# Turning the routed activation: from four TensorE transpositions and a PSUM copy to sixteen VectorE transpositions in SBUF

## The chip, the cores and the metric

The kernel runs on one core of a Trainium2 chip. The metric is the device time of one execution in microseconds (us); the time before is the median of three executions. One more execution was recorded by the profiler, and all rows below come from it.

## What is computed

The input x has 1250 rows of 768. Two attention layers over a graph of 21250 edges and two row norms come first. They are not touched by the change and take the first 1925 us or so. The last part is a feed-forward layer with 16 experts. Each row picks four of them, and for each picked expert it adds

```python
up = silu(xt @ Wu[e] + bu[e])        # 768 -> 512
gt = xt @ Wg[e] + bg[e]              # 768 -> 512
act = up * gt * w_full[:, e]         # one weight for each row and expert
y  += act @ Wd[e] + w_full[:, e] * bd[e]   # 512 -> 768
```

All of it is in fp32. The change is in the step between `act` and the product with `Wd`.

## The kernel before

The (row, expert) pairs are sorted by expert and cut into tiles of 128 pairs of one expert each. In this run there are 46 such tiles, worked on by `routed_experts`. The five engines run programs of their own that meet in semaphores. `in_pairs` writes each engine's program as `first()`, a loop over pairs of `step`s with buffer numbers k = 1 and 0, and `last()`. In the step of tile n:

- TensorE runs `gate` (6 products of 128x128 by 128x512 into `psG[k]`), then `turn_act` of tile n-1 (lines 2560 to 2566: it waits for `act_made` and issues four 128x128 transpositions of `aa`, the activation, into the first bank of `psX`), then `up` (6 products into `psU[k]`). It waits until VectorE has copied the turned activation out of `psX` (`actT_made`), and then runs `turn_x` of tile n+1 (6 transpositions of the gathered rows into `psX`, line 2533) and `down` of tile n-1 (8 products of 128x128 by 128x384 into `psY`, line 2577). `down` waits for `actT_made` and for `y_taken`. A product in fp32 shows as two MATMULs in the trace, so that gate and up have 12 each and down has 16.
- VectorE runs `take_act` of tile n-1 (line 2670: the copy from `psX` into `aT`, 128x512), then `add_biases` of tile n (lines 2653 and 2656, out of `psG` and `psU`), `multiply` of tile n (line 2663, which writes `aa`), and `add_y` of tile n-1 (line 2678, out of `psY`). `add_y` raises `y_taken`.
- ScalarE runs the silu of tile n (line 2621, between `add_biases` and `multiply`) and then `take_x` of tile n+1 (lines 2614 and 2615, out of `psX` into `xT`), for which `gate` of tile n+1 waits.
- GpSimd gathers the rows of later tiles into `xe` (line 2477) and adds finished tiles to the table of sums in HBM (line 2494).
- SyncE loads the weights of the run after next into one of three slots (`load_expert`, lines 2412 and 2416). A run is the tiles of one expert.

`xT`, `aa`, `aT`, `y`, `psG` and `psU` have two buffers each. `last()` has no next tile to work on: on TensorE it runs gate and up of the last tile, down of the tile before it, and then turn_act and down of the last tile. On VectorE it runs `add_y` of the last tile but one and then `take_act` of the last tile.

Of the kernel before, what the change touches and what calls it, by code (L numbers as in the profile page):

```python
# [7 lines left out]
P = 128  # L8
# [1684 lines left out]
KH = HID // P  # L1693
# [706 lines left out]
            work.dve(dve)  # L2400


def load_expert(sp, K, A, n):

    e = sp.value_load(K.tile_expert[0:1, bass.ds(n, 1)], min_val=0, max_val=NE - 1)
    slot = sp.value_load(K.run_slot[0:1, bass.ds(n, 1)], min_val=0, max_val=SLOTS - 1)  # L2406
    loads = sp.value_load(K.run_loads[0:1, bass.ds(n, 1)], min_val=LOADS, max_val=LOADS * TM)  # L2407

    sp.wait_ge(K.weights_in, loads)
    sp.nop(nofuse=True)  # L2410
    for dram, at, n, w in MATRICES:
        sp.dma_start(K.W[:, bass.ds(slot, 1), at:at + n * w].rearrange("p s (k n) -> p (s k) n", n=w),  # L2412
                     A["L0_ffn_" + dram][bass.ds(e, 1)].rearrange("e (k p) n -> p (e k) n", p=P))\
          .then_inc(K.weights_in, 16)
    for name, at, w in BIASES:
        sp.dma_start(K.W[:, bass.ds(slot, 1), BR + at:BR + at + w].rearrange("p s n -> p (s n)"),  # L2416
                     A["L0_ffn_" + name][bass.ds(e, 1), :].broadcast_to([P, w])).then_inc(K.weights_in, 16)


def routed_experts(nc, K, A):  # L2420


    C = 2
    with ExitStack() as ctx:
# [3 lines left out]
        def sb(n, shape, dt):  # L2428
            return ctx.enter_context(nc.sbuf_tensor(f"routed_{n}", shape, dt))
        W, weights_in, x_in, xe = K.W, K.weights_in, K.rows_in, K.xe  # L2430
        y_out = [sem(f"y_out{k}") for k in range(2)]
        x_turned, xT_made, up_made, silu_made, act_made, act_turned, actT_made, y_made, y_taken = (
            sem("x_turned"), sem("xT_made"), sem("up_made"), sem("silu_made"), sem("act_made"), sem("act_turned"),
            sem("actT_made"), sem("y_made"), sem("y_taken"))
        index_set, place_set, y_free = sem("index_set"), sem("place_set"), sem("y_free")
        ix = [sb(f"ix{k}", [P, 1], I32) for k in range(2)]
# [89 lines left out]
        @block.tensor  # L2526
        def _(pe):
            def turn_x(n, k, it):

                pe.wait_ge(x_in[k], 16 * it + 16)  # L2530
                pe.nop(nofuse=True)
                for c in range(KC):
                    last = pe.transpose(psX[:, c // 4, (c % 4) * P:(c % 4 + 1) * P], xe[:, k, c * P:(c + 1) * P],  # L2533
                                        K.ident[:, :])
                last.then_inc(x_turned, 1)

            def slot_of(n):
                return pe.value_load(K.run_slot[0:1, bass.ds(n, 1)], min_val=0, max_val=SLOTS - 1)

            def product(ps, at, k, s):  # L2540
                for c in range(KC):
                    last = pe.matmul(ps[:, :], xT[:, k, c, :], W[:, bass.ds(s, 1), at + c * HID:at + (c + 1) * HID],  # L2542
                                     start=(c == 0), stop=(c == KC - 1))
                return last

            def gate(n, k, it):

                pe.wait_ge(xT_made, n + 1)
                pe.wait_ge(act_made, n - 1 + C)
                loads = pe.value_load(K.run_loads[0:1, bass.ds(n, 1)], min_val=LOADS, max_val=LOADS * TM)  # L2550
                pe.wait_ge(weights_in, loads + LOADS)
                pe.nop(nofuse=True)
                s = slot_of(n)
                product(psG[k], WG, k, s).then_inc(gate_made, 1)
                return s

            def up(n, k, s):
                product(psU[k], WU, k, s).then_inc(up_made, 1)

            def turn_act(n, k):  # L2560

                pe.wait_ge(act_made, n + 1 + C)
                pe.nop(nofuse=True)
                for c in range(KH):
                    last = pe.transpose(psX[:, 0, c * P:(c + 1) * P], aa[:, k, c * P:(c + 1) * P], K.ident[:, :])  # L2565
                last.then_inc(act_turned, 1)

            def down(n, k):
                s = slot_of(n)

                pe.wait_ge(actT_made, n + 1)
                pe.wait_ge(y_taken, n + 1)
                pe.nop(nofuse=True)
                for a in range(2):
                    for c in range(KH):
                        cols = WD + c * DM + a * HALF
                        last = pe.matmul(psY[:, a, 0:HALF], aT[:, k, c, :], W[:, bass.ds(s, 1), cols:cols + HALF],  # L2577
                                         start=(c == 0), stop=(c == KH - 1))
                last.then_inc(y_made, 1)

            def first():
                turn_x(0, 0, 0)
                up(0, 0, gate(0, 0, 0))
                turn_x(1, 1, 0)

            def step(n, k, it):
                s = gate(n, k, it)
                turn_act(n - 1, 1 - k)
                up(n, k, s)

                pe.wait_ge(actT_made, n)
                pe.nop(nofuse=True)
                turn_x(n + 1, 1 - k, it + (1 if k else 0))
                down(n - 1, 1 - k)

            def last(turn):
                n = 2 * turn + 1
                s = gate(n, 1, turn)
                turn_act(n - 1, 0)
                up(n, 1, s)  # L2600
                down(n - 1, 0)
                turn_act(n, 1)
                down(n, 1)
            in_pairs(pe, first, step, last)

        @block.scalar
# [29 lines left out]
        @block.vector  # L2636
        def _(dve):

            dve.sem_inc(x_turned, C)
            dve.sem_inc(act_made, C)  # L2640
            dve.sem_inc(y_made, C)
            def slot_of(n):
                return dve.value_load(K.run_slot[0:1, bass.ds(n, 1)], min_val=0, max_val=SLOTS - 1)  # L2643

            def bias(s, at, w):
                return W[:, bass.ds(s, 1), BR + at:BR + at + w].rearrange("p s n -> p (s n)")

            def add_biases(n, k):

                s = slot_of(n)  # L2650
                dve.wait_ge(gate_made, n + 1)
                dve.nop(nofuse=True)
                dve.tensor_tensor(gg[:, k, :], psG[k][:, :], bias(s, HID, HID), ALU.add).then_inc(gated, 1)
                dve.wait_ge(up_made, n + 1)
                dve.nop(nofuse=True)
                dve.tensor_tensor(su[:, k, :], psU[k][:, :], bias(s, 0, HID), ALU.add).then_inc(biased, 1)  # L2656

            def multiply(n, k):
                dve.wait_ge(gated, n + 1)
                dve.nop(nofuse=True)  # L2660
                dve.wait_ge(silu_made, n + 1)
                dve.nop(nofuse=True)
                dve.scalar_tensor_tensor(out=aa[:, k, :], in0=gg[:, k, :], in1=su[:, k, :],
                                         scalar=K.pairs[:, bass.ds(n, 1), 1].bitcast(F32),
                                         op0=ALU.mult, op1=ALU.mult).then_inc(act_made, 1)

            def take_act(n, k):
                dve.wait_ge(act_turned, n + 1)
                dve.nop(nofuse=True)
                dve.tensor_copy(aT[:, k, :, :].rearrange("p c n -> p (c n)"), psX[:, 0, :]).then_inc(actT_made, 1)  # L2670

            def add_y(n, k, it):

                dve.wait_ge(y_made, n + 1 + C)
                dve.nop(nofuse=True)
                dve.wait_ge(y_free, n - 1 + C)
                dve.nop(nofuse=True)
                dve.scalar_tensor_tensor(out=y[:, k, :].rearrange("p (a n) -> p a n", a=2),  # L2678
                                         in0=bias(slot_of(n), 2 * HID, DM).rearrange("p (a n) -> p a n", a=2),
                                         scalar=K.pairs[:, bass.ds(n, 1), 1].bitcast(F32),  # L2680
                                         in1=psY[:, :, 0:HALF], op0=ALU.mult, op1=ALU.add).then_inc(y_taken, 1)

            def first():
                add_biases(0, 0)
                multiply(0, 0)

            def step(n, k, it):
                take_act(n - 1, 1 - k)
                add_biases(n, k)
                multiply(n, k)  # L2690
                add_y(n - 1, 1 - k, it if k else it - 1)

            def last(turn):
                take_act(2 * turn, 0)
                add_biases(2 * turn + 1, 1)
                multiply(2 * turn + 1, 1)
                add_y(2 * turn, 0, turn)
                take_act(2 * turn + 1, 1)
                add_y(2 * turn + 1, 1, turn)
            in_pairs(dve, first, step, last)  # L2700
# [84 lines left out]
```

## Time and profile before

| what | value |
|---|---|
| median of 3 executions | 2744.27 us (2743.79 to 2746.21) |
| the profiled execution, its own time | 2744.51 us |
| its span, first to last instruction | 2742.8 us |
| busy over the whole span | TensorE 2429.5 us (89%), VectorE 1798.1 (66%), ScalarE 1256.3 (46%), GpSimd 997.4 (36%) |
| mean granted TensorE clock | 0.950 of full speed |

The span is 1.7 us shorter than the execution's own time. The busy shares are means over stages with different limits. The part in question runs from about 1929 us to 2728 us of the span.

### The profile page before, as it was taken

The numbers are of one execution on the slowest core, as the hardware profiler recorded it, in microseconds if no ns is written. First come the engines' busy times: TensorE is split into PE (matmuls) and PEld (weight loads), VectorE is DVE, ScalarE is ACT, GpSimd is POOL, SyncE is SP. The second block draws the span as 40 slices with busy tenths as digits, with TensorE's granted clock in tenths as the row PEclk, the third lists the DMA queues.
The fourth block names the chain that finished last, engine by engine and source line by source line (L and its number), as shares of the span: only waits on it lengthen the run. The fifth ranks groups of instructions, "written<-read, shape, count | busy, mean of one in ns | idle before, by whom it ended". The sixth has DMA issues, their size and how long they took to land. (4 is left out here: it accounts for less than half of the span.)

```text
span 2742.8 us, 50937 instructions
## 1 busy us (share of the span) xinstructions
PE 2429.5 (89%) x9260; PEld 1405.8 (51%) x9261; DVE 1798.1 (66%) x7091; ACT 1256.3 (46%) x4239; POOL 997.4 (36%) x1367
## 2 busy tenths in 40 slices
PE   4997999929997997999929994998799999999995
PEld 2554555515554664555515553886355555555552
DVE  4886999959997977999959997767122222222221
ACT  1005999928885206999928885620000000000000
POOL 0104666527774104666537773210111111111110
PEclk9999999959998999999959997999899999999997
DMA  4006888819885006888748884212732462334223
GB/s 155 22 24 202 264 265 265 263 56 307 303 308 192 28 25 214 267 265 264 245 155 303 301 305 142 63 47 106 243 91 46 131 218 46 71 103 128 46 49 76
DMA packets 137625, 452.84 MB, mean 165 GB/s; under 512 B 20849, under 2 KB 44818, under 8 KB 137470
## 3 DMA queue, kind: packets, MB, share of 16 engines
q0 software_dynamic: 69664, 328.90, 38.2%
q1 hardware_dynamic: 67890, 123.14, 13.8%
q8 instruction: 27, 0.44, 0.1%
q14 instruction: 44, 0.36, 0.0%
HBM read 417.66 MB, written 38.30 MB: 166 GB/s over the span
## 5 line engine op out<-in xcount | busy, mean ns | idle before, releaser
L1047 PE MATMUL lg_ps<-hd_parts,lg_ohT 128*128 x2208 | 438.5, 329 | 48.9 <-ACT lg_ohT L1095 27.2
L949 POOL DMA_INDIRECT lg_hse<-hs_table,src_columns x368 | 352.9, 959 | 328.3 <-POOLq L806 123.2
L1147 DVE CUSTOM_DVE_ANT_0 lg_tt<-lg_tt,lg_arow 128x96 f32<-128x96 f32 x2208 | 408.0, 245 | 0.0
L1047 PEld LDWEIGHTS lg_ps<-hd_parts,lg_ohT 128*128 128x128 bf16 x2208 | 208.6, 97 | 307.9 <-issue 190.5
L2621 ACT ACTIVATE h<-h 128x512 f32<-128x512 f32 x46 | 28.9, 629 | 707.0 <-DVE h L2656 707.0
L1051 PE MATMUL lg_ps<-lg_hse,ident 128*128 128x388 f32 x736 | 300.6, 490 | 0.0
L2542 PE MATMUL routed_psG<-expert_weights,h 128*128 x552 | 250.9, 605 | 12.2 <-issue 12.2
L1312 PE MATMUL ag_ps<-expert_weights 128*128 128x388 f32 x736 | 242.1, 492 | 12.9 <-ACT expert_weights L1327 12.7
L1312 PE MATMUL ag_ps<-ag_msg,ag_oh 128*128 128x388 f32 x736 | 242.5, 493 | 11.7 <-DVE ag_msg L1354 11.7
L2577 PE MATMUL routed_psY<-expert_weights,h 128*128 x736 | 246.8, 489 | 2.5 <-DVE h L2670 2.5
L2542 PE MATMUL routed_psU<-expert_weights,h 128*128 x552 | 244.5, 592 | 0.0
L1327 ACT ACTIVATE expert_weights<-expert_weights,logits 128x96 f32<-128x96 f32 x736 | 205.5, 361 | 49.2 <-DMA expert_weights<-hs_table,src_columns 42.4
L1327 ACT ACTIVATE ag_msg<-ag_hse,logits 128x96 f32<-128x96 f32 x736 | 205.2, 361 | 48.1 <-DMA ag_hse<-hs_table,src_columns 43.0
L2486 POOL COPY routed_iy<-pairs 128x1 int32 (+1 forms) x46 | 8.3, 181 | 569.2 <-DVE h L2678 569.2
L949 POOL DMA_INDIRECT expert_weights<-hs_table,src_columns x184 | 183.9, 999 | 86.5 <-issue 54.9
L949 POOL DMA_INDIRECT ag_hse<-hs_table,src_columns x184 | 182.6, 993 | 86.2 <-issue 55.6
L1312 PEld LDWEIGHTS ag_ps<-expert_weights 128*128 128x128 f32 x736 | 140.3, 191 | 114.5 <-issue 16.4
L1312 PEld LDWEIGHTS ag_ps<-ag_msg,ag_oh 128*128 128x128 f32 x736 | 141.0, 192 | 112.9 <-issue 14.2
L1077 ACT ACTIVATE lg_tt<-lg_tt 128x96 f32<-128x96 f32 x736 | 196.8, 276 | 1.1 <-DVE lg_tt L1144 1.1
L1133 DVE TENSOR_TENSOR lg_tt<-lg_ps,lg_hse 128x776 f32<-128x776 f32 x184 | 175.3, 953 | 18.8 <-PE lg_ps L1047 18.8
L2577 PEld LDWEIGHTS routed_psY<-expert_weights,h 128*128 128x128 f32 x736 | 137.1, 191 | 89.5 <-issue 5.0
L2542 PEld LDWEIGHTS routed_psG<-expert_weights,h 128*128 128x128 f32 x552 | 107.0, 194 | 138.7 <-issue 127.3
(415 smaller groups left out, 3939.9 us busy)
## 6 DMA issues: line engine op xcount, KB each, us to landing
lg_dstrow<-sorted_dst SPq DMA_DIRECT2D x184, 128.0 KB, 4.9
expert_weights<-in_L_ffn_Wu_dram SPq DMA_DIRECT2D x9, 1536.0 KB, 10.9
expert_weights<-in_L_ffn_Wg_dram SPq DMA_DIRECT2D x9, 1536.0 KB, 14.4
expert_weights<-in_L_ffn_Wd_dram SPq DMA_DIRECT2D x9, 1536.0 KB, 17.2
lg_hse<-hs_table,src_columns POOLq DMA_INDIRECT x368, 5.2
xn_table<-expert_weights SPq DMA_DIRECT2D x11, 384.0 KB, 4.1
hs_table<-proj_row SPq DMA_DIRECT2D x10, 388.0 KB, 2.3
hs_table<-mid_row SPq DMA_DIRECT2D x10, 388.0 KB, 2.4
```

What stands on the lines that cost most here:

```text
L949: self.pool.indirect_dma_start(self.hse[:, k, j, :], None, self.K.hs_tab, bass.IndirectOffsetOnAxis(ap=self.K.srccol[:, 2 * n + j:2 * n + ...
L1047: last = pe.matmul(ps[q][j][:, a, 0:HW], ohT[:, k % ONEHOT_SLOTS, j * P:(j + 1) * P], K.hdp[:, bass.ds(b, 1), part_, a * HW:(a + 1) * HW], ...
L1051: last = pe.matmul(ps[q][j][:, a, 0:HW], K.ident[:, :], hse[:, k, j, a * HW:(a + 1) * HW], start=False, stop=True)
L1077: last = act.activation(half, half, ACT.Copy, accum_out=part[:, k, H + h:H + h + 1])
L1133: dve.tensor_tensor(tt[:, k, 0, :, :], ps[k % 2][0][:, :, 0:HW], hse[:, k, 0, :].rearrange("p (a n) -> p a n", a=2), ALU.add).then_inc(sum ...
L1147: last = dve.tensor_tensor_reduce(out=t4[:, x // HH, cols], in0=t4[:, x // HH, cols], in1=arow[:, x // HH % 2, cols], scale=1.0, scalar=0. ...
L1312: last = pe.matmul(ps[k][:, a, 0:HW], oh[:, k, j, :], msg[:, k, j, a * HW:(a + 1) * HW], start=(j == 0), stop=(j == 1))
L1327: last = act.activation(msg[:, k, 1, at:at + HD], hse[:, k, 1, at:at + HD], ACT.Copy, scale=K.lg[:, bass.ds(n, 1), H + h:H + h + 1].rearra ...
L2486: pool.tensor_copy(iy[k][:, :], K.pairs[:, bass.ds(n, 1), 0]).then_inc(place_set, 1)
L2542: last = pe.matmul(ps[:, :], xT[:, k, c, :], W[:, bass.ds(s, 1), at + c * HID:at + (c + 1) * HID], start=(c == 0), stop=(c == KC - 1))
L2577: last = pe.matmul(psY[:, a, 0:HALF], aT[:, k, c, :], W[:, bass.ds(s, 1), cols:cols + HALF], start=(c == 0), stop=(c == KH - 1))
L2621: act.activation(su[:, k, :], su[:, k, :], ACT.Silu).then_inc(silu_made, 1)
```

## The change

`turn_act` goes from TensorE's program, with its semaphore `act_turned`. TensorE's wait for `actT_made` ahead of `turn_x` goes too, since the turned activation no longer passes through `psX`. `take_act` on VectorE now waits for `act_made` of its own tile. It then issues sixteen transpositions for each tile: for each group of 32 tokens and each group of 32 of the 128 lanes of a chunk, it reads 32 partitions by 4 chunks by 32 columns of `aa`, and writes 32 partitions by 4 chunks by 32 tokens of `aT`. Only the last of the sixteen raises `actT_made`.

```diff
+SQUARE = 32
...
-            def turn_act(n, k):
-
-                pe.wait_ge(act_made, n + 1 + C)
-                pe.nop(nofuse=True)
-                for c in range(KH):
-                    last = pe.transpose(psX[:, 0, c * P:(c + 1) * P], aa[:, k, c * P:(c + 1) * P], K.ident[:, :])
-                last.then_inc(act_turned, 1)
...
             def step(n, k, it):
                 s = gate(n, k, it)
-                turn_act(n - 1, 1 - k)
                 up(n, k, s)
-
-                pe.wait_ge(actT_made, n)
-                pe.nop(nofuse=True)
                 turn_x(n + 1, 1 - k, it + (1 if k else 0))
                 down(n - 1, 1 - k)
...
             def last(turn):
                 n = 2 * turn + 1
                 s = gate(n, 1, turn)
-                turn_act(n - 1, 0)
                 up(n, 1, s)
                 down(n - 1, 0)
-                turn_act(n, 1)
                 down(n, 1)
...
             def take_act(n, k):
-                dve.wait_ge(act_turned, n + 1)
+                dve.wait_ge(act_made, n + 1 + C)
                 dve.nop(nofuse=True)
-                dve.tensor_copy(aT[:, k, :, :].rearrange("p c n -> p (c n)"), psX[:, 0, :]).then_inc(actT_made, 1)
+                for q in range(P // SQUARE):
+                    tokens = slice(q * SQUARE, (q + 1) * SQUARE)
+                    for r in range(P // SQUARE):
+                        units = slice(r * SQUARE, (r + 1) * SQUARE)
+                        last = dve.transpose(aT[units, k, :, tokens],
+                                             aa[tokens, k, :].rearrange("p (c u) -> p c u", c=KH)[:, :, units])
+                last.then_inc(actT_made, 1)
```

## Rows read from the trace of the kernel before

**Rows 1.** Chain of waits, 1900 us to the end, its shares by line.

```profile
by line: PE routed_psY L2577 28.4%; PE routed_psG L2542 28.1%; PE routed_psU L2542 27.5%; PE routed_psX L2533 3.4%; PE routed_psX L2565 2.3%; DMA expert_weights<-in_L_ffn_bd_dram 1.3%; issue 1.1%; SPq L2416 0.6%; SPq L2412 0.2%; POOL token_
```

**Rows 2.** Windows: length, busy time and instructions by engine, clock, DMA share, GB/s.

```profile
1966.40:2683.80 717.40, 717.40 (x2169) 372.93 (x2167) 166.36 (x217) 61.07 (x132) 127.34 (x170) 1.00 0.37 97
```

**Rows 3.** Timeline of one tile: start, duration, engine, line, instruction, [idle <-releaser].

```profile
2302.85 5.31 PE L2542 MATMUL routed_psG<-expert_weights,h 128*128 x12
...
2304.12 1.01 DVE L2678 SCALAR_TENSOR_TENSOR h<-expert_weights,pairs,routed_psY 128x768 f32<-128x768 f32 x1 [4.35 <-issue]
...
2308.00 0.60 PE L2565 MATMUL routed_psX<-ident,h 128*128 128x128 f32 x4
...
2308.43 5.32 PE L2542 MATMUL routed_psU<-expert_weights,h 128*128 x12
...
2308.70 0.69 DVE L2670 COPY h<-routed_psX 128x512 f32<-128x512 f32 x1 [3.57 <-PE routed_psX L2565]
2308.87 1.00 POOL L2477 DMA_INDIRECT pen_last<-xn_table,routed_ix x1 [0.76 <-POOL routed_ix L2474]
...
2310.48 0.69 DVE L2653 TENSOR_TENSOR h<-routed_psG,expert_weights 128x512 f32<-128x512 f32 x1 [1.09 <-issue]
...
2313.59 0.82 PE L2533 MATMUL routed_psX<-ident,pen_last 128*128 128x128 f32 x6
...
2313.96 0.69 DVE L2656 TENSOR_TENSOR h<-routed_psU,expert_weights 128x512 f32<-128x512 f32 x1 [2.79 <-PE routed_psU L2542]
...
2314.24 5.33 PE L2577 MATMUL routed_psY<-expert_weights,h 128*128 x16
2314.75 0.63 ACT L2621 ACTIVATE h<-h 128x512 f32<-128x512 f32 x1 [15.18 <-DVE h L2656]
...
2315.59 0.75 DVE L2663 SCALAR_TENSOR_TENSOR h<-h,pairs 128x512 f32<-128x512 f32 x1 [0.93 <-ACT h L2621]
2315.76 0.38 ACT L2615 ACTIVATE h<-routed_psX 128x256 f32<-128x256 f32 x1
...
2319.41 5.31 PE L2542 MATMUL routed_psG<-expert_weights,h 128*128 x12
```

**Rows 4.** All transpositions of line 2565: duration min/median/max in ns, first and last start.

```profile
L2565 PE MATMUL routed_psX<-ident,h x184: 272/273/273, 1960.3 to 2705.2; 128*128 128x128 f32 x184
```

**Rows 5.** VectorE instruction groups by shape: busy us, mean ns of one | idle.

```profile
L905 DVE TENSOR_TENSOR proj_prod<-proj_row,proj_arow 128x768 f32<-128x768 f32 x20 | 19.1, 957 | 0.7
...
L2316 DVE TENSOR_TENSOR head_lane_oh<-head_lanef,iota_free 128x512 f32<-128x512 f32 x10 | 6.9, 692 | 0.3
...
L756 DVE TENSOR_TENSOR pen_carry<-tables_whole,tables_link 8x192 f32<-8x192 f32 x2 | 0.7, 345 | 0.1
```

**Rows 6.** Timeline of VectorE in the first attention layer: start, duration.

```profile
300.20 0.24 DVE L1147 CUSTOM_DVE_ANT_0 lg_tt<-lg_tt,lg_arow 128x96 f32<-128x96 f32 x1
300.38 0.07 DVE L1147 DVE_READ_ACCUMULATOR2_ANT lg_part<- 128x1 f32 x1
300.38 0.24 DVE L1147 CUSTOM_DVE_ANT_0 lg_tt<-lg_tt,lg_arow 128x96 f32<-128x96 f32 x1
```

**Rows 7.** Timeline of the first tiles, TensorE's gate after a wait.

```profile
1945.55 0.82 PE L2533 MATMUL routed_psX<-ident,pen_last 128*128 128x128 f32 x6
...
1952.52 7.96 PE L2542 MATMUL routed_psG<-expert_weights,h 128*128 x12 [6.15 <-issue]
```

**Rows 8.** Timeline of the end: the last two tiles.

```profile
2699.74 5.32 PE L2577 MATMUL routed_psY<-expert_weights,h 128*128 x16
...
2704.90 0.60 PE L2565 MATMUL routed_psX<-ident,h 128*128 128x128 f32 x4
2706.17 1.01 DVE L2678 SCALAR_TENSOR_TENSOR h<-expert_weights,pairs,routed_psY 128x768 f32<-128x768 f32 x1 [3.68 <-issue]
2707.10 0.68 DVE L2670 COPY h<-routed_psX 128x512 f32<-128x512 f32 x1
...
2708.05 7.12 PE L2577 MATMUL routed_psY<-expert_weights,h 128*128 x16 [2.55 <-DVE h L2670]
```

More of the change, by code:

```diff
@@ L2431, in routed_experts @@
         y_out = [sem(f"y_out{k}") for k in range(2)]
-        x_turned, xT_made, up_made, silu_made, act_made, act_turned, actT_made, y_made, y_taken = (
-            sem("x_turned"), sem("xT_made"), sem("up_made"), sem("silu_made"), sem("act_made"), sem("act_turned"),
+        x_turned, xT_made, up_made, silu_made, act_made, actT_made, y_made, y_taken = (
+            sem("x_turned"), sem("xT_made"), sem("up_made"), sem("silu_made"), sem("act_made"),
             sem("actT_made"), sem("y_made"), sem("y_taken"))
```

## The prediction

> **What bounds the kernel now.** I read the busy slices of the page first: in the last quarter TensorE is at nine tenths or more while VectorE is at two. The chain of waits over this part says the same by line: TensorE's products and transpositions hold nearly all of it, the four transpositions of line 2565 among them with 2.3% of 843 us, which is 19.4 us, and no line of VectorE is among those with 0.2% or more [rows 1]. The window from the first full tile to the last one in the loop shows TensorE busy for all of its 717.40 us at a granted clock of 1.00, the 2.4 GHz level [rows 2]. "Busy" can hide pipelined ends, so I take starts from the timeline of one tile [rows 3]. Gate starts at 2302.85, the four transpositions at 2308.00, up at 2308.43, turn_x at 2313.59, down at 2314.24, the next gate at 2319.41. These are pieces of 5.15, 0.43, 5.16, 0.65 and 5.17 us, and a tile of 16.56 us without a hole. The routed part is bound by TensorE's own work, tile after tile; what else runs must only arrive in time.
>
> **The change, removed from TensorE.** The four transpositions show 273 ns each [rows 4], but they overlap, and from the start of the first to the start of up they take 0.43 us. This is the number that counts, since the twelve MATMULs of up start right behind. There are 184 of them, so 46 tiles [rows 4]. In 45 of them they stand in the full stream of a step: 45 x 0.43 = 19.35 us come off. The 46th stands at the end and is counted there. The removed wait for actT_made ahead of turn_x costs nothing today: turn_x starts 5.16 us after up, which is what twelve MATMULs take.
>
> **Added to VectorE.** The copy of line 2670 (0.69 us) goes, and sixteen transpositions of 32 partitions by 128 elements come. No DVE transposition is in this trace, so its price t (start to start) is bounded by the nearest rows. From 957 ns for 768 elements and 692 for 512 [rows 5] an element costs 1.04 ns, and 128 elements would take 692 - 384 x 1.04 = 293 ns. Few partitions are not cheaper: 8x192 takes 345 ns [rows 5], where the same line gives 359. Below lies the pace of independent small instructions: 96 elements start every 0.18 us though each lasts 0.24 [rows 6]. Above, four cycles for an element in place of one would be 0.69 us, the row of 512 elements. I take t = 0.29, since an element for each step is the form of every plain row, and the range keeps 0.18 and 0.69. The sixteen then take 4.64 us.
>
> The skill has a rule that chooses between 0.18 and 0.29: the Trainium skill, "VectorE: DVE Perf Modes", section "Two Vector instructions with no wait between them", says that an instruction whose output starts in another group of 32 partitions than the last output did is held until the earlier ones are finished. Here every transposition writes another group than the one before, so by it they don't overlap. The rows with the pace of 0.18 all write from partition 0, so the trace neither shows nor denies it. By the overlap the end would be 16 x 0.11 = 1.8 us shorter than I say, and nothing else would move.
>
> **Is it covered?** Take T as the start of gate. Today add_y ends at T + 2.28, and VectorE then idles for 3.57 us until the transpositions arrive at T + 5.85 [rows 3]. The new take_act waits only for the product that VectorE itself wrote in the step before, at 2316.34 of a tile that started at 2302.85, so it starts at T + 2.28 and ends at T + 6.92. Who waits for that? Down of tile n-1 starts at T + 10.96 in the new order (5.15 + 5.16 + 0.65). At the end of the trace down starts 0.27 us after the copy ends (2707.78 to 2708.05, [rows 8]), so VectorE must be done at T + 10.69. Slack: 3.77 us. Behind take_act on VectorE the bias of gate waits. It came 1.09 us after the copy [rows 3] and would run from T + 8.01 to T + 8.70. The bias of up can't start before T + 10.68 in the new order (11.11 today, less 0.43), so it isn't late, nor are silu, take_x and multiply behind it. take_x ends at T + 13.29 today, 12.86 then, and the next gate comes at T + 16.13. GpSimd's two DMA issues now run beside busy VectorE time. Its gather at T + 6.02 serves the turn_x of the next step, 21 us on, so a delay of a few us there costs nothing; SyncE's queue is moved past nothing. The cover is gone when t passes 8.41 / 16 = 0.526 us.
>
> **The end.** In last() nothing is left to cover the sixteen. Call D = 2704.90 the end of down of the last tile but one [rows 8]. Today the copy starts at D + 2.20, right behind add_y, and the last down starts at D + 3.15. Then the last transposition ends at D + 2.20 + 4.64 = 6.84, and down starts at D + 7.11: 3.96 us later. TensorE's idle time grows from 2.55 to 7.1 us, and the clock pays for that. After 2.55 us of idle the last down took 7.12 us, against 5.32 at full clock, 1.8 us more [rows 8]. After 6.15 us of idle a gate took 7.96 in place of 5.31, 2.65 more [rows 7, 3]. I take the second, as the nearer idle time: 0.9 us are added. Bounds: nothing, and a whole down at the 1.2 GHz level, 5.17 - 1.8 = 3.4 us. The end costs 3.96 + 0.9 = 4.9 us.
>
> **Sum.** -19.35 + 4.9 = -14.5 us. The profiled execution took 2744.51 us, so 2730.0 us. It stands 0.24 us above the median of 2744.27, which is within the spread of the runs, and I leave it. A difference under 0.2% (5.5 us) can't be told from no change here.
>
> **Rivals.**
> (a) VectorE becomes the bound. If a transposition costs over 0.526 us, down waits for actT_made in every tile. Each 0.1 us above costs 1.6 us in each of 45 tiles, 72 us. The gain is eaten at about t = 0.54. With four cycles for an element (0.69 us) a tile loses 16 x (0.69 - 0.526) = 2.6 us and wins 0.43, so 45 x 2.2 = 99 us are lost, and the end grows by 11.0 - 0.7 + 3 = 13 us: 2744.5 + 99 + 13, about 2857 us. For it: nothing in the trace prices this instruction, and its output jumps between partitions and columns. Against it: every other form in the trace goes at 1.04 ns an element or faster. Chance 0.10. A rule of the skill speaks this way: the same page advises TensorE for a 128x128 transposition and VectorE only for one within 32x32. Yet its section "The three transpose paths" gives 311 ns for VectorE over 128x128 in bf16; as an estimate for each of the sixteen this would give 0.3 us more at the end than my sum. No run here shows it yet.
> (b) The seam isn't closed. If the first weight load of up can't hide behind the last product of gate as the transposition's does now, or the waits left in place cost a little in each tile, some 0.1 to 0.25 us of the 0.43 stay. Then the gain is 45 x 0.2 = 9 less the end's 4.9, about 4 us: 2740 us, no measurable change. Against it: at the seams from turn_x to down and from down to gate, where the stationary operand changes too, the pace holds (5.17 us for 16). Chance 0.04.
> (c) Covered in the loop, but dearer at the end: t between 0.35 and 0.526 by contention with GpSimd, or by a fixed cost of such an instruction. The loop still wins 19.35, the end costs up to 2.20 + 8.4 + 0.27 - 3.15 = 7.7 and up to 3.4 for the clock: 2736 us at most. Chance 0.14.
> The forecast itself (t from 0.18 to 0.35, 2727 to 2732 us) has 0.72.
>
> **How the numbers follow.** Low: t = 0.18 makes the end 1.8 us shorter, and without the clock term 0.9 more: 2727.3, so 2727. High: the far end of (c), 2736, and 1 us for the spread of the runs: 2737. This holds the forecast and (c), and leaves out (a) and (b). Faster by over 0.2%: 0.72 + 0.14 = 0.86. Within: 0.04. Slower: 0.10.
>
> **What the profile would show.** In the timeline of a tile: gate, up, turn_x and down without a hole, 16.13 us from gate to gate; sixteen transpositions behind add_y at T + 2.28, done near T + 6.9; then the bias of gate, with idle time ahead of the bias of up as now. No row of TensorE waiting for VectorE in the loop. At the end one idle time of about 7 us ahead of the last down, and that down at 7 to 8 us. It would be wrong if a transposition lasts over 0.5 us, if the tile stays near 16.5 us, or if the waits of TensorE name the lines of take_act in each tile.

## The result, and the profile after

| | before | changed |
|---|---|---|
| median of 5 executions | 2744.87 us | 2731.70 us (2729.73 to 2733.95) |
| ratio to before, with its 95% interval | | 0.9949 (0.9938 to 0.9961) |
| span of the profiled execution | 2742.8 us | 2728.4 us |
| VectorE busy | 1798.1 us | 1985.2 us |
| TensorE busy | 2429.5 us | 2414.1 us |

By the medians the kernel became 13.2 us faster; the ratio says 0.5%. The forecast was 14.5 us. The spans of the two profiled executions differ by 14.4 us.

The timeline of one tile of the changed kernel answers to [rows 3]. Its columns are start, duration, engine, line and instruction.

```profile
2310.42 5.31 PE L2545 MATMUL routed_psG<-expert_weights,h 128*128 x12
2311.48 1.01 DVE L2673 SCALAR_TENSOR_TENSOR h<-expert_weights,pairs,routed_psY 128x768 f32<-128x768 f32 x1 [4.13 <-PE routed_psY L2572]
2312.41 5.04 DVE L2663 STREAM_TRANSPOSE h<-h 32x128 f32<-32x128 f32 x16
...
2315.57 5.31 PE L2545 MATMUL routed_psU<-expert_weights,h 128*128 x12
...
2317.56 0.69 DVE L2642 TENSOR_TENSOR h<-routed_psG,expert_weights 128x512 f32<-128x512 f32 x1
2320.72 0.82 PE L2536 MATMUL routed_psX<-ident,pen_last 128*128 128x128 f32 x6
2321.09 0.69 DVE L2645 TENSOR_TENSOR h<-routed_psU,expert_weights 128x512 f32<-128x512 f32 x1 [2.83 <-PE routed_psU L2545]
2321.37 5.33 PE L2572 MATMUL routed_psY<-expert_weights,h 128*128 x16
...
2326.54 5.31 PE L2545 MATMUL routed_psG<-expert_weights,h 128*128 x12
2327.80 1.01 DVE L2673 SCALAR_TENSOR_TENSOR h<-expert_weights,pairs,routed_psY 128x768 f32<-128x768 f32 x1 [4.34 <-issue]
2328.73 5.04 DVE L2663 STREAM_TRANSPOSE h<-h 32x128 f32<-32x128 f32 x16
```

From gate to gate it is 16.12 us, where it was 16.56. Up now starts 5.15 us after gate, with no seam between them. The sixteen transpositions stand behind add_y, take 5.04 us and end 3.9 us before down starts. VectorE still idles 2.83 us ahead of the bias of up, as it did before.

The group of the transpositions, by line, with the busy time, the mean of one in ns and the idle time before them:

```profile
L2663 DVE STREAM_TRANSPOSE h<-h 32x128 f32<-32x128 f32 x736 | 222.4, 302 | 16.6 <-issue 7.1
```

One takes 302 ns. The distance from start to start is (5.04 - 0.30) / 15 = 0.316 us, which is t.

The end of the changed kernel, which answers to [rows 8]:

```profile
2680.39 5.32 PE L2572 MATMUL routed_psY<-expert_weights,h 128*128 x16
...
2686.82 1.01 DVE L2673 SCALAR_TENSOR_TENSOR h<-expert_weights,pairs,routed_psY 128x768 f32<-128x768 f32 x1 [3.69 <-issue]
2687.75 5.04 DVE L2663 STREAM_TRANSPOSE h<-h 32x128 f32<-32x128 f32 x16
...
2693.05 8.39 PE L2572 MATMUL routed_psY<-expert_weights,h 128*128 x16 [7.34 <-DVE h L2663]
```

Down of the last tile but one ends at D = 2680.39 + 5.16 = 2685.55. The last down starts at D + 7.50 (D + 3.15 before) and takes 8.39 us (7.12 before). Of all TensorE's instructions in the loop and behind it, this is the only one for which the waits name VectorE. The list of TensorE's waits from 1950 us on is complete with three rows (waiting instruction, what it waited for, us in total, times, longest):

```profile
PE routed_psY L2572 <- DVE h L2663: 7.3, 1, 7.3
PE routed_psG L2545 <- DMA expert_weights<-in_L_ffn_bd_dram: 6.5, 1, 6.5
PE routed_psG L2545 <- issue: 3.1, 1, 3.1
```

**Where the time went.** D lies 2704.90 - 2685.55 = 19.35 us earlier than before. Then 4.35 us are lost up to the start of the last down and 1.27 in it. The copy of the result to the output, issued at 2728.76 before and 2714.49 now, gives back 0.5 us of its own. The sum is -19.35 + 5.6 - 0.5 = -14.3 us.

That D moved by just the number of the forecast, to the hundredth, is chance. From the gate of tile 2 to the gate of tile 44 there are 42 tiles. The first two rows are from before, the last two from the changed kernel:

```profile
1971.71 5.31 PE L2542 MATMUL routed_psG<-expert_weights,h 128*128 x12
2667.09 5.31 PE L2542 MATMUL routed_psG<-expert_weights,h 128*128 x12
```
```profile
1971.95 5.31 PE L2545 MATMUL routed_psG<-expert_weights,h 128*128 x12
2648.89 5.31 PE L2545 MATMUL routed_psG<-expert_weights,h 128*128 x12
```

That is 695.38 and 676.94 us, or 16.557 and 16.118 us a tile: 0.439 us each, 18.4 us in the 42. The first tiles and the last step won another 1.5 us up to D. Against this the gate of tile 1 started 0.63 us later in the changed kernel (1953.15 against 1952.52), which leaves 19.35. From one trace to another that start moves by more than this: in the traces of this document it lies between 1951.9 and 1955.2 us.

### The profile page after: what moved, and what is told of

Read it like the earlier page. It is cut to its first block and busy times, and to the rows that moved or that the text cites. A ratio compares the mean times of both kernels' runs of the same rounds, so it can differ in the third digit from the quotient of the medians.

```text
span 2728.4 us, 51122 instructions
## 1 busy us (share of the span) xinstructions
PE 2414.1 (88%) x9076; PEld 1390.0 (51%) x9077; DVE 1985.2 (73%) x7781; ACT 1256.6 (46%) x4239; POOL 999.7 (37%) x1367
## 5 line engine op out<-in xcount | busy, mean ns | idle before, releaser
L2663 DVE STREAM_TRANSPOSE h<-h 32x128 f32<-32x128 f32 x736 | 222.4, 302 | 16.6 <-issue 7.1
L2673 DVE SCALAR_TENSOR_TENSOR h<-expert_weights,pairs,routed_psY 128x768 f32<-128x768 f32 x46 | 46.6, 1014 | 200.4 <-PE routed_psY L2572 100.5
## 6 DMA issues: line engine op xcount, KB each, us to landing
expert_weights<-in_L_ffn_Wg_dram SPq DMA_DIRECT2D x9, 1536.0 KB, 14.4
```

The source lines that it names most:

```text
L2663: last = dve.transpose(aT[units, k, :, tokens], aa[tokens, k, :].rearrange("p (c u) -> p c u", c=KH)[:, :, units])
```

## The experiments

The theory: the loop wins the time that four instructions take in TensorE's stream, as long as the sixteen stay under the cover of gate, up and turn_x; the end loses, by a late start of the last down and by a lower clock in it. All times are medians where nothing else is said. The kernels of this section ran in three batches, beside which the kernel before had medians between 2744.8 and 2745.6 us. The 2731.7 us of the changed kernel, with which I compare, come from the result above, where the kernel before had 2744.87. Differences of under 1 us between the kernels mean nothing.

**The gain in the loop: four dummy transpositions put back.**

```diff
+            def turn_nothing():
+                for c in range(KH):
+                    pe.transpose(psX[:, 0, c * P:(c + 1) * P], K.ident[:, :], K.ident[:, :])
...
                 s = gate(n, k, it)
+                turn_nothing()
                 up(n, k, s)
```

> The changed kernel, with four TensorE transpositions of the identity put back between gate and up, which nobody reads and nobody waits for. Theory: the gain in the loop is the time of these four instructions in TensorE's stream, 0.43 us in each of 45 tiles, so the kernel is 19.3 us slower than the changed one: 2751 us, and a tile takes 16.55 us. Rival: part of the gain came from the two waits that went (for act_made ahead of the transpositions, for actT_made ahead of turn_x); then a tile stays below 16.5 us and the time below 2745 us.

Measured: 2749.40 us (10 runs, ratio to before 1.0014, 1.0004 to 1.0023). Its timeline, two gates with the seam between gate and up:

```profile
2303.20 5.31 PE L2545 MATMUL routed_psG<-expert_weights,h 128*128 x12
2308.36 0.60 PE L2565 MATMUL routed_psX<-ident 128*128 128x128 f32 x4
2308.79 5.32 PE L2545 MATMUL routed_psU<-expert_weights,h 128*128 x12
...
2319.76 5.31 PE L2545 MATMUL routed_psG<-expert_weights,h 128*128 x12
```

The tile is back at 16.56 us, with nobody waiting for the four. The two waits that the change removed were worth nothing in the loop: from the gate of tile 2 to that of tile 44 this kernel takes the 695.38 us of the kernel before. The time is 17.7 us up in place of 19.3, and two things are in the difference of 1.6 us. The call stands in `step` and not in `last()`, so the dummies run in 44 tiles and not in 45, which is 0.4 us. And the last down took 7.09 us here in place of 8.39 (see the clock, below), which is 1.3.

**The slack: 24 and 32 transpositions for each tile.** Both kernels add the extra ones ahead of the sixteen, into a spare buffer: for q in (0, 1) and for q in (0, 1, 2, 3).

```diff
+                for q in (0, 1):
...
+                        dve.transpose(spare[units, :, tokens],
+                                      aa[tokens, k, :].rearrange("p (c u) -> p c u", c=KH)[:, :, units])
```

> The changed kernel, with eight further VectorE transpositions a tile into a spare buffer, ahead of the sixteen: 24 x 0.315 = 7.6 us. Theory: under the 8.4 us of slack, so the loop stays at 16.12 us a tile, and only the end grows by 2.5 us and up to 0.5 for the clock: 2734.5 us. Rival: VectorE is already close to being the bound (the next to be late is the bias of gate or GpSimd's issues), and each tile grows by tenths of a us: 2740 us or more.

> The changed kernel, with sixteen further VectorE transpositions a tile into a spare buffer, ahead of the sixteen: 32 x 0.315 = 10.1 us. Theory: that is over the 8.4 to 8.7 us of slack by 1.4 us. Down waits for actT_made in each of 45 tiles, a tile takes 17.5 us, and the end grows by 5 us and up to 1.5 for the clock: 2731.7 + 62 + 6 = 2800 us. Rival: down is not what is late next (the work can slide into the next tile), then the loop stays at 16.12 us and the time at 2738 us.

Measured: 2735.11 us with 24 and 2810.09 us (ratio to before 1.0236, 1.0219 to 1.0253) with 32. The tile with 24 takes 16.12 us, as without the extra ones. Only in the last step does the first of the two downs wait for VectorE, 0.59 us. The forecast of the slack had not looked at that place. VectorE starts its transpositions there 4.8 us after the gate and not 2.0 to 2.2, behind 6.13 us of idle time for which the trace names no wait, and there is no turn_x (0.65 us) ahead of down. TensorE's waits for VectorE with 24, the last down's 10.2 us among them:

```profile
PE routed_psY L2573 <- DVE h L2670: 10.8, 2, 10.2
```

The tile with 32, from its timeline:

```profile
2309.62 5.31 PE L2546 MATMUL routed_psG<-expert_weights,h 128*128 x12
...
2311.62 5.04 DVE L2664 STREAM_TRANSPOSE h<-h 32x128 f32<-32x128 f32 x16
...
2316.68 5.05 DVE L2670 STREAM_TRANSPOSE h<-h 32x128 f32<-32x128 f32 x16
2319.93 0.82 PE L2537 MATMUL routed_psX<-ident,pen_last 128*128 128x128 f32 x6
2321.76 0.69 DVE L2643 TENSOR_TENSOR h<-routed_psG,expert_weights 128x512 f32<-128x512 f32 x1
2321.99 5.42 PE L2573 MATMUL routed_psY<-expert_weights,h 128*128 x16 [1.24 <-DVE h L2670]
...
2327.24 5.31 PE L2546 MATMUL routed_psG<-expert_weights,h 128*128 x12
...
2339.82 5.42 PE L2573 MATMUL routed_psY<-expert_weights,h 128*128 x16 [1.46 <-DVE h L2670]
```

and its waits of TensorE:

```profile
PE routed_psY L2573 <- DVE h L2670: 73.6, 45, 12.4
```

The last transposition ends at 2321.73 and down starts 0.26 us later. What is late next is down, as the slack said: in 43 tiles of the loop with 1.24 to 1.73 us of idle time, and for both downs of the last step. The tiles come in two lengths by turns, 17.62 us (the one shown) and mostly 17.82, since take_act starts by turns at T + 2.0 and T + 2.2. Their mean is 17.75 us, where I expected 17.5.

The step from 24 to 32 lies between 7.6 and 10.1 us of VectorE time, on both sides of the 8.4 us that the prediction gave. The size of the delay says it closer: down starts at T + 12.37 in the tile shown, where it starts at T + 10.95 without the extra ones. So 10.11 us of transpositions are 1.42 too long, and the cover is 8.7 us in this tile and 8.5 in the other kind.

The total is 8 to 10 us above the expected one. The spans differ by 80.0 us, and the starts assign nearly all of them: 0.85 us by a later gate of tile 2, 68.65 in the 42 tiles up to the gate of tile 44 (745.59 against 676.94 us), 2.7 from there to the last gate, and 7.3 from the last gate to the last down. What the expectation had too small is the tile, by 0.25 us, and the last step.

**The end, put back as it was.** The last tile is turned by TensorE into psX and copied, as in the kernel before.

```diff
                 down(n - 1, 0)
+                turn_act(n, 1)
                 down(n, 1)
...
                 add_y(2 * turn, 0, turn)
-                take_act(2 * turn + 1, 1)
+                copy_act(1)
```

> The changed kernel, with only the last tile turned as before (four TensorE transpositions and the copy out of PSUM). Theory: the loop keeps its 16.12 us a tile, and the end goes back to 3.15 us from the end of the last down but one to the start of the last down, and to 7.1 us for that down, in place of 7.50 and 8.39. So 5.6 us less than the changed kernel: 2726 us. Rival: the 14 us gained are what the loop gave, and the end is not where the rest went: then 2731.7 us, as the changed kernel.

Measured: 2726.45 us, ratio to before 0.9929 (0.9916 to 0.9943). The last down starts at D + 3.15 and takes 7.12 us, as expected, which is 4.35 and 1.27 us less than in the changed kernel. The medians differ by 5.25 us, and the executions of the two kernels don't overlap (up to 2726.89 here, from 2729.73 there). The 5.6 us that the change lost at the end are these. (The profiled spans differ by 3.2 us only, since the routed part began 2.8 us later in this trace, at 1931.70 us against 1928.91.)

**The end, with the sixteen ahead of add_y.** In the last step VectorE runs take_act of the last tile right behind multiply.

```diff
                 multiply(2 * turn + 1, 1)
+                take_act(2 * turn + 1, 1)
                 add_y(2 * turn, 0, turn)
-                take_act(2 * turn + 1, 1)
```

> The changed kernel, with one exchange on VectorE in the last step: the sixteen transpositions of the last tile stand ahead of add_y of the tile before it. Theory: they then run beside the last down but one and end about 2.6 us after it; add_y follows (1.0 us), and the last down starts 3.9 us after the end of the one before in place of 7.50, and takes 0.9 to 1.2 us less: 2727 us. Rival: the exchange makes add_y late and y_taken becomes the wait, so that nothing is won: 2731 us.

Measured: 2727.27 us. The last down starts at D + 4.00, as expected, with add_y as its releaser. It took 8.38 us, not some 7.3: the start was right, and the clock term was not. The median, 4.4 us below the changed kernel's, can't tell these two terms apart; its executions lie between 2723.6 and 2729.1 us.

**The clock, by itself: useless products between the last two downs.** A function `warm` issues products of 128x128 by 128x512 into psG[0]: eight of them (16 MATMULs) in the changed kernel, or four (8 MATMULs) together with the exchange above.

```diff
                 down(n - 1, 0)
+                warm(s)
                 down(n, 1)
```

> The changed kernel, with four idle products' worth of work doubled: eight 128x128 by 128x512 products (16 MATMULs, 6.9 us) into a free bank of PSUM between the last two downs, which nobody reads. Theory: the clock stays at its 2.4 GHz level, the last down takes 5.3 us in place of 8.39, and starts at the same time, 7.5 us after the one before: 3.1 us less, 2728.6 us. Rival: the last down is slow for another cause (its stationary operand arrives late from VectorE), then it stays at 8.4 us and 2731.7 us.

> The exchange on VectorE in the last step (sixteen transpositions ahead of add_y), and four products (8 MATMULs, 3.4 us) that nobody reads between the last two downs of TensorE. Theory (start of the last down and clock are two separate terms of the end): it starts about 3.9 us after the end of the one before and takes 5.4 us, so 3.0 us less than with the exchange alone: 2724 us. Rival: the clock falls all the same in the half us that stays idle, and the time is 2727 us.

Measured: 2728.97 us and 2724.28 us. The ends of the two timelines, the first kernel first:

```profile
2685.95 7.03 PE L2565 MATMUL routed_psG<-expert_weights,h 128*128 x16
...
2693.45 5.42 PE L2577 MATMUL routed_psY<-expert_weights,h 128*128 x16 [0.48 <-DVE h L2669]
```

```profile
2684.43 3.60 PE L2565 MATMUL routed_psG<-expert_weights,h 128*128 x8
...
2688.43 5.42 PE L2577 MATMUL routed_psY<-expert_weights,h 128*128 x16 [0.40 <-issue]
```

The last down starts where it started without the filler, and takes 5.42 us in place of 8.39 and 8.38. The granted clock is 1.00 throughout these two downs; in the changed kernel it is 0.50 for the first 6 us of the last down. The data and the waits are the same, so the 3 us are the clock's, and the late start and the clock are two terms that can be removed one without the other.

**How far transpositions overlap: halves, and the other loop order.** Each of these two kernels was executed once (2728.78 and 2730.47 us), so their times say nothing, and I use their traces.

```diff
-                        last = dve.transpose(aT[units, k, :, tokens],
...
+                        for h in range(2):
+                            last = dve.transpose(aT[units, k, 2 * h:2 * h + 2, tokens],
...
```

The input is cut in the same two halves. The other kernel exchanges the loops:

```diff
-                for q in range(P // SQUARE):
-                    tokens = slice(q * SQUARE, (q + 1) * SQUARE)
-                    for r in range(P // SQUARE):
-                        units = slice(r * SQUARE, (r + 1) * SQUARE)
+                for r in range(P // SQUARE):
+                    units = slice(r * SQUARE, (r + 1) * SQUARE)
+                    for q in range(P // SQUARE):
+                        tokens = slice(q * SQUARE, (q + 1) * SQUARE)
```

> The changed kernel, with each transposition of 4 chunks cut into two of 2 chunks, one behind the other: 32 a tile, of 64 elements for each partition. Of each pair the second reads and writes the same 32 partitions as the first. Theory (an instruction that moves to other partitions is held until the one before it is finished): the first of a pair starts about 0.25 us after the one before it, the second about 0.15 us after the first, 6.4 us for the 32. Rival (each is held alike, or none is): all 32 have one distance, 0.25 us (8 us in all) or 0.15 us (4.8 us).

> The changed kernel with the two loops over the sixteen exchanged: the output stays on the same 32 partitions for four instructions, and the input moves at each. Theory (held when either side moves): 0.315 us from start to start, 5.04 us for the sixteen, as before. Rival (only the output's partitions count): three of four start after 0.2 us, 3.7 us for the sixteen.

With halves, four starts in a row of one tile, each from a short stretch of the timeline:

```profile
2311.54 0.23 DVE L2664 STREAM_TRANSPOSE h<-h 32x64 f32<-32x64 f32 x1
```
```profile
2311.70 0.19 DVE L2664 STREAM_TRANSPOSE h<-h 32x64 f32<-32x64 f32 x1
```
```profile
2311.91 0.23 DVE L2664 STREAM_TRANSPOSE h<-h 32x64 f32<-32x64 f32 x1
```
```profile
2312.08 0.19 DVE L2664 STREAM_TRANSPOSE h<-h 32x64 f32<-32x64 f32 x1
```

The distances are 0.16, 0.21 and 0.17 us: the second of a pair starts 0.07 us before the first has ended, and the next pair starts 0.02 us after the second has ended. The alternation is the one that was expected; its sizes are smaller (6.0 us for the 32, not 6.4). With the loops exchanged, the input moves to other partitions at each instruction while the output stays on the same ones for four instructions:

```profile
2312.15 5.04 DVE L2663 STREAM_TRANSPOSE h<-h 32x128 f32<-32x128 f32 x16
```

That is 5.04 us again. In the changed kernel it was the output that moved at each instruction, while the input stayed for four. So a move on either side alone is enough to keep them apart. By the rule in the Trainium skill, "VectorE: DVE Perf Modes", section "Two Vector instructions with no wait between them" (an instruction that changes the group of 32 partitions on either side is held), both traces come out as they did. The starts agree with it; that the cause is this and nothing else about the layout was not tried further.

**A shorter end.** With the loop of the changed kernel, the last tile is turned by TensorE into psG[0], which is free by then. The copy stands ahead of add_y, and the last down writes to psX, so that it needn't wait for y_taken.

```diff
                 down(n - 1, 0)
+                turn_act(n, 1)
-                down(n, 1)
+                down(n, 1, psX, False)
...
+                copy_act(1)
                 add_y(2 * turn, 0, turn)
-                take_act(2 * turn + 1, 1)
-                add_y(2 * turn + 1, 1, turn)
+                add_y(2 * turn + 1, 1, turn, psX)
```

> The changed kernel's loop, with another end: the last tile is turned by TensorE into a free bank (psG[0]) and copied by VectorE ahead of add_y, and the last down writes to psX, so that it waits for actT_made alone. Theory: the last down starts 1.7 us after the end of the one before in place of 7.50; after so short an idle time the clock holds or falls for a part (5.4 to 7.1 us for that down): 7.1 to 8.8 us less than the changed kernel, 2723 to 2724.6 us, below both kernels. Rival: add_y of the last tile but one, which now comes behind the copy, delays the end instead, and the time stays at 2726 us as with the old end.

Measured: 2721.48 us (2720.85 to 2722.58), ratio to before 0.9918 (0.9904 to 0.9931). It is the fastest of all kernels here, 10.2 us below the changed one. Its end:

```profile
2684.72 0.60 PE L2567 MATMUL routed_psG<-ident,h 128*128 128x128 f32 x4
2685.43 0.69 DVE L2679 COPY h<-routed_psG 128x512 f32<-128x512 f32 x1 [3.12 <-PE routed_psG L2567]
2686.38 5.42 PE L2580 MATMUL routed_psX<-expert_weights,h 128*128 x16 [1.06 <-DVE h L2679]
2686.53 1.01 DVE L2687 SCALAR_TENSOR_TENSOR h<-expert_weights,pairs,routed_psY 128x768 f32<-128x768 f32 x1 [0.41 <-issue]
```

The last down starts at D + 1.66 and the clock holds through the 1.06 us of idle time. The granted clock is 1.00 in the whole of this down. Against the changed kernel this is 5.84 us by the start and 2.97 by the clock, 8.8 in all. The other 1.4 us of the median are within the spread of the runs.

## Why the prediction was right

- **The four transpositions are worth 0.43 us in each of 45 tiles, not their 0.60 us of busy time and not less.** Right: a tile is 0.439 us shorter, and the four put back as dummies bring 16.56 us a tile again. That D came exactly the 19.35 us of the sum earlier is chance, as shown above. The seam closed (5.15 us from gate to up), so rival (b) fell.
- **The price of a VectorE transposition, t = 0.29.** It is 0.316, inside the bounds of 0.18 and 0.69, and 8% above the line drawn through the rows of other instructions. The sixteen took 5.04 us in place of 4.64. Rival (a), a slower instruction, fell.
- **The cover.** Right: take_act started at T + 1.99 in the tile shown and at T + 2.19 in the next, where T + 2.28 was foretold, and ended at T + 7.03 and T + 7.23. Before as after, add_y starts by turns near T + 1.06 and T + 1.27 (2304.12 - 2302.85 in [rows 3]), and the forecast read the later kind. The other 0.08 us are that the first transposition starts just before add_y's end. The bias of gate came with no 1.09 us of idle time ahead of it. So that gap is not paid behind every instruction; what made it is not shown. The limit of 8.4 us held: 7.6 us are free in the loop, and with 10.1 us the delay of down puts it at 8.5 to 8.7.
- **The end.** Its start was 4.35 us later, not 3.96; the 0.4 us are those of t. The clock took 1.27 us, not 0.9. Together 5.6 us against 4.9. Both terms were a little small, and 0.5 us came back behind the last tile. That the clock term came near is partly luck: it was read from the row with the nearest idle time, and the runs show that the idle time alone doesn't set the price (last section). The kernel with the dummies paid no more after 7.34 us of idle time than the kernel before did after 2.55.
- **What the forecast passed over** is that the loss at the end is avoidable: it was written as a cost of the change, though VectorE has 2.4 us free beside the last down but one, and TensorE can turn the last tile into a PSUM bank that is free by then.

The ground that the prediction gave against rival (a) was weaker than it says. It isn't so that every other form in the trace goes at 1.04 ns an element or faster. The scans of the first part take 2.19:

```profile
L1231 DVE TENSOR_TENSOR_SCAN sm_fw<-pen,sm_lgT 128x1536 f32<-128x1536 f32 x1 | 3.4, 3358 | 0.0
```

As an estimate, with the fixed part of the plain rows (692 - 512 x 1.04 = 160 ns) and 2.08 ns an element for the rest, 128 elements would take 0.43 us. That is under the limit of 0.526, but it is the case of rival (c) and not of the forecast. That a transposition keeps the pace of the plain rows was a guess, and it came true.

## What to carry to other kernels

When one engine is busy without a hole, an instruction taken out of its stream is worth its distance from start to start, and sixteen instructions in place of one on another engine cost nothing, as long as they end before the one that waits for them starts. Work out that slack from one tile's timeline, and then look at the first and the last iteration by themselves, where the cover is missing. A loop's body and its last step needn't use the same method: the best version here turns on VectorE in the loop and on TensorE at the end.

## What the runs showed that I had not expected

The clock's price after an idle time is not set by the length of that time alone. The changed kernel, the one with the loops exchanged and the one with the dummies all let TensorE idle for 7.34 us ahead of the last down, which then took 8.39, 8.38 and 7.09 us. Two windows of the changed kernel, with the granted clock in the column before the DMA share and GB/s (the last down starts at 2693.05):

```profile
2697.00:2699.00 2.00, 2.00 (x5) 1.04 (x4) 0.00 (x0) 0.00 (x0) 0.00 (x0) 0.50 0.00 0
2699.00:2701.00 2.00, 2.00 (x8) 1.17 (x6) 0.00 (x0) 0.00 (x0) 0.00 (x0) 0.98 0.00 0
```

and of the kernel with the dummies (the last down starts at 2712.20):

```profile
2714.00:2716.00 2.00, 2.00 (x5) 0.99 (x4) 0.00 (x0) 0.00 (x0) 0.00 (x0) 0.60 0.00 0
2716.00:2718.00 2.00, 2.00 (x8) 1.21 (x7) 0.00 (x0) 0.00 (x0) 0.00 (x0) 1.00 0.00 0
```

In the first the clock was back at the 2.4 GHz level about 6 us after the start, in the second after 3.4. After only 3.84 us of idle time (sixteen ahead of add_y) the last down took 8.38 us, and with 24 transpositions, after 10.24 us, 8.09. Halves, after 8.31 us, gave 7.71, and 32 transpositions, after 12.40 us, 8.32. The full pace is 5.32 us. So for the last down the price of a gap of 2.5 us or more was 1.8 to 3.1 us, and it can't be told closer from the idle time. It can even be next to nothing. The gate of the last tile follows 3.1 to 4.1 us of idle time in every kernel here. In all but one it took 6.9 to 7.1 us in place of 5.31, but with the halves it took 5.41:

```profile
2667.39 5.41 PE L2545 MATMUL routed_psG<-expert_weights,h 128*128 x12 [3.09 <-issue]
```

After 0.40 to 2.00 us of idle time (2.00 with 32 transpositions) a down took 5.42 us, only 0.1 more than at full pace. What decides the price of a longer gap stays open here.
